# Cross-attention with an exact top-k threshold: three counting passes a tile in place of four

**Profile.** The page is one execution under the profiler, slowest core; times in us unless marked ns, Lnnn a source line. Parts: engine busy times, 40 slices in busy tenths (PEclk is TensorE's granted clock), DMA queues, the critical chain, the costliest instruction groups (busy, mean ns, idle before and its releaser), DMA issues.

```text
span 1310.2 us, 21916 instructions
## 1 busy us (share of the span) xinstructions
PE 967.2 (74%) x6024; PEld 589.5 (45%) x6024; DVE 1110.3 (85%) x3157; ACT 1093.2 (83%) x1657; POOL 829.4 (63%) x2137
## 2 busy tenths in 40 slices
PE   6863276766777777777777777776777777789897
PEld 5642143443444444444444444443444444447676
DVE  4437999999999999999999999999999999967123
ACT  1256899999999999999999999999999999962310
POOL 3065776666777777777777777777777777750102
PEclk8767566666555565555555555666555555568898
DMA  5343011111111111111111111111111111300000
GB/s 179 106 126 110 1 17 18 18 18 18 17 18 17 18 18 18 17 13 15 17 18 18 18 18 18 18 18 17 18 13 15 17 18 28 72 2 9 7 1 17
DMA packets 74011, 37.36 MB, mean 29 GB/s; under 512 B 44653, under 2 KB 67202, under 8 KB 73866
## 3 DMA queue, kind: packets, MB, share of 16 engines
q1 hardware_dynamic: 73866, 35.78, 14.1%
HBM read 27.88 MB, written 7.87 MB: 27 GB/s over the span
## 4 chain that ended last, share of the span: by engine, by line
ACT 44%; PE 19%; DVE 16%; issue 12%; DVEq 3%; POOL 3%; POOLq 3%; DMA 0%; SPq 0%; ACTq 0%
ACT signs L806 35%; ACT arena L819 7%; PE ps L1081 7%; DVE cand L1499 4%; DVE y L1493 3%; PE ps L1189 3%; PE ps L1063 3%; DVE arena L1679 2%; PE ps L1066 2%; DVEq L1496 2%; DVE drop L1708 2%; ACT parts L828 1%; PE ps L1020 1%; PE ps L979 1%; POOL trial L569 1%
## 5 line engine op out<-in xcount | busy, mean ns | idle before, releaser
L806 ACT ACTIVATE signs<-arena,trial 128x1601 int8<-128x1601 f32 x512 | 832.0, 1644 | 31.9 <-DVE arena L1679 15.2
L1063 PE MATMUL ps<-qst,kst 74*128 74x256 bf16 (+1 forms) x832 | 318.5, 389 | 172.7 <-ACT arena L819 100.7
L1066 PE MATMUL ps<-ident_b,drop 128*128 128x128 bf16 (+1 forms) x1664 | 322.4, 296 | 0.0
L1499 DVE MAX8 cand<-y 128x8 f32<-128x228 f32 (+1 forms) x896 | 279.9, 383 | 10.9 <-issue 0.9
L819 ACT ACTIVATE arena<-ps 128x512 f32<-128x512 f32 (+1 forms) x448 | 227.0, 576 | 42.6 <-PE ps L1066 41.8
L1679 DVE TENSOR_SCALAR_CACHE_REDUCE arena<-ps,shift 128x1601 f32<-128x1601 f32 x128 | 240.4, 1878 | 15.7 <-PE ps L1115 9.2
L1066 PEld LDWEIGHTS ps<-ident_b,drop 128*128 128x128 bf16 (+1 forms) x1664 | 231.3, 139 | 44.8
L1493 DVE SCALAR_TENSOR_TENSOR y<-arena,trial 128x1601 f32<-128x1601 f32 x128 | 242.4, 1894 | 2.4
L1063 PEld LDWEIGHTS ps<-qst,kst 74*128 74x128 bf16 (+1 forms) x832 | 116.0, 139 | 256.8 <-ACT arena L819 132.9
L1081 PE MATMUL ps<-arena,V_all 128*9 128x256 f32 (+1 forms) x1664 | 218.4, 603 | 17.3 <-ACT arena L819 16.5
L1115 PE MATMUL ps<-kst,qst 72*128 72x512 bf16 (+1 forms) x512 | 184.5, 510 | 34.6 <-DVE arena L1679 34.5
(11 more groups left out here) (214 smaller groups left out, 1223.2 us busy)
## 6 DMA issues: line engine op xcount, KB each, us to landing
kst<-k_parts SPq DMA_DIRECT2D x192, 75.0 KB
k_parts<-arena SPq DMA_DIRECT2D x12, 400.2 KB, 3.1
arena<-in_ctxT SPq DMA_DIRECT2D x4, 800.5 KB, 6.2
arena<-in_ctx SPq DMA_DIRECT2D x4, 768.0 KB
qst<-q_parts SPq DMA_DIRECT2D x192, 12.0 KB
qst<-tops SPq DMA_DIRECT2D x128, 0.5 KB
V_all<-in_W SPq DMA_DIRECT2D x1, 1536.0 KB
q_parts<-drop SPq DMA_DIRECT2D x18, 64.0 KB, 1.6
```

Source lines behind the costliest of these rows:

```text
L806: act.activation(signs[:, k, :], S_at(g, k), ACT.Sign, bias=trial[:, col(t)], scale=-1.0, accum_out=sgn[r % 2][:, col(t)]).then_inc(s_cnt[ ...
L1063: pe.matmul(ps_x(x)[0:m, q:q + L], kst[0:3 * PART + 2, n % HR, c * P:c * P + m], qst[0:3 * PART + 2, n % HR, :], start=True, stop=False)
L1066: mm = pe.matmul(ps_x(x)[0:m, q + t * P:q + t * P + P], drop[h * QT + t][:, c * P:c * P + m], ident_b[:], start=False, stop=(t == QT - 1))
L1499: dve.max(cand[:, k, 8 * i:8 * i + 8], y[k % 2][:, i * SEG:e])
```

**Timings so far.**

| what | value |
|---|---|
| time, median of 3 runs | 1308.99 us (1301.48 to 1310.45) |
| profiled execution: own time / span | 1311.95 us / 1310.2 us |
| TensorE busy | 967.2 us (74%) |
| VectorE busy | 1110.3 us (85%) |
| ScalarE busy | 1093.2 us (83%) |
| GpSimd busy | 829.4 us (63%) |
| counts on ScalarE (L806) | x512, 832.0 us, 1644 ns each |
| chain that ended last | ScalarE 44%, TensorE 19%, VectorE 16%, issue 12% |

**Reference program.**

```python
scores = jnp.einsum('bhqd,bhkd->bhqk', Q, K) / math.sqrt(d_k)   # Lk = 1601
topk = max(1, int(TOPK_FACTOR * Lk))                            # 800
topk_scores, topk_idx = jax.lax.top_k(scores, topk)
sm = jax.nn.softmax(topk_scores, axis=-1)
attn = jnp.zeros_like(scores).at[b_idx, h_idx, q_idx, topk_idx].set(sm)
ctx = jnp.einsum('bhqk,bhkd->bhqd', attn, V)
```

**Patch.** The fourth count of each tile goes. `third_step` no longer interpolates: from the third count it works out a bound `reach`, at or above the third trial, up to which `select` lets scores through. `order` counts, among the 24 sorted candidates, those above and those at or above the third trial, and completes the rank with that; four masks a group remain on VectorE. The steps' constants change, the exponentials on ScalarE are placed between other counts, and TensorE does one piece of scores ahead of the values instead of behind them. The core of the diff:

```diff
-AIM = 8
-LEAN = 0.2
+AIM = 7
-STIFF0, STIFF1 = 400.0, 600.0
+STEP0, STEP1, BEND, STIFF = 1.03, 0.937, 0.564, 800.0
+LEAST, STRETCH = 4.0, 1.0
...
             def third_step(g, h):
                 pool.wait_ge(s_cnt[2], G * g + (h + 1) * QT)
-                c, k = col(g * G + h * QT, QT), col(h * QT, QT)
-                pool.tensor_scalar(f_off[:, k], sgn[0][:, c], -1.0, AIMED, ALU.mult, ALU.add)
-                pool.tensor_scalar(f_lo[:], sgn[0][:, c], LEAN - 1, AIMED * (1 - LEAN), ALU.mult, ALU.add)
-                pool.tensor_scalar(f_hi[:], sgn[0][:, c], -1 - LEAN, AIMED * (1 + LEAN), ALU.mult, ALU.add)
-                pool.drain()
-                gains(f_off, h)
...
+                c, q = col(g * G + h * QT, QT), col(h * QT, QT)
+                pool.tensor_scalar(f_up[:, q], sgn[0][:, c], -STRETCH, 2 * STRETCH * (LEAST - TOPK + NK / 2), ALU.mult, ALU.add)
+                pool.drain()
+                pool.tensor_scalar(f_up[:, q], f_up[:, q], 0.0, None, ALU.max)
+                pool.drain()
                 for j in range(QT):
-                    t = g * G + h * QT + j
-                    pool.tensor_scalar(trial[:, col(t)], f_u[:, col(j)], gain[:, col(j)], goal[:, col(h * QT + j)],
+                    t, k = g * G + h * QT + j, h * QT + j
+                    pool.tensor_scalar(reach[:, col(g % 2 * G + k)], f_up[:, col(k)], unit[:, col(t)], trial[:, col(t)],
                                        ALU.mult, ALU.add).then_inc(s_thr[3], 1)
...
                 counts(s - 1, 2, 0)
                 if s >= 3:
                     exps(s - 3, 3, 6)
-                counts(s - 1, 2, 1)
                 if s >= 3:
                     exps(s - 3, 6, 9)
-                counts(s - 1, 3, 0)
+                counts(s - 1, 2, 1)
                 if s >= 3:
                     exps(s - 3, 9, 12)
                     copy_parts(s - 3, 0)
-                counts(s - 1, 3, 1)
-                if s >= 3:
                     exps(s - 3, 12, 14)
                     heads_out(s - 3, 0)
...
                 scores(s, 3)
                 if s >= 3:
+                    exps(s - 3, 9, 12)
                     values_of(s - 3, 0)
-                    exps(s - 3, 9, 12)
...
             def select(g, k):
                 t = g * G + k
-                dve.wait_ge(s_cnt[3], t + 1)
+                dve.wait_ge(s_thr[3], t + 1)
                 sc = S_at(g, k)
-                dve.scalar_tensor_tensor(y[k % 2][:], sc, trial[:, col(t)], sc, ALU.is_le, ALU.mult)
+                dve.scalar_tensor_tensor(y[k % 2][:], sc, reach[:, col(g % 2 * G + k)], sc, ALU.is_le, ALU.mult)
...
-                        dve.tensor_scalar(rank[:], sgn[1][:, col(g * G, G)], 0.5, TOPK - NK / 2 + 0.25, ALU.mult, ALU.add)
+                        dve.tensor_scalar(rank[:], sgn[0][:, col(g * G, G)], 0.5, TOPK - NK / 2, ALU.mult, ALU.add)
...
-                        if i == 0:
-                            dve.tensor_scalar(rank[:], rank[:], 2.0 ** 23, -2.0 ** 23, ALU.add, ALU.add)
                         dve.drain()
+                dve.drain()
+                level = trial[:, col(g * G, G)].unsqueeze(2).broadcast_to([P, G, NV - 1])
+                dve.tensor_tensor(hit, top[:, :, 0:NV - 1], level, ALU.is_gt)
+                dve.tensor_tensor(pick, top[:, :, 0:NV - 1], level, ALU.is_ge)
+                dve.tensor_tensor(low[:], seg8[:], top[:, :, NV - 1], ALU.max)
+                dve.drain()
+                dve.tensor_reduce(over[:], hits[:].rearrange("p k i n -> p k (i n)"), AX.X, ALU.add)
+                dve.drain()
+                dve.scalar_tensor_tensor(rank[:], over[:], 0.5, rank[:], ALU.mult, ALU.add)
                 dve.drain()
```

More of the change, by code:

```diff
@@ L96, in build @@
         top = sb("top", [P, G, NV])
-        hit = sb("hit", [P, G, NV - 1])
-        pick = sb("pick", [P, G, NV - 1])
+        hits = sb("hits", [P, G, 2, NV - 1])
+        hit, pick = (hits[:, :, i, :] for i in range(2))
         nxt = sb("nxt", [P, G])
         found, early, full, tied = (sb(n, [P, G]) for n in ("found", "early", "full", "tied"))
+        low, over = (sb(n, [P, G]) for n in ("low", "over"))
+        reach = sb("reach", [P, 2 * G])
         c_one4 = sb("c_one4", [P, G])
@@ L119, in build @@
         f_off, w_off, i_off = (sb(n, [P, G]) for n in ("f_off", "w_off", "i_off"))
-        slope, goal = sb("slope", [P, G]), sb("goal", [P, G])
         f_at = sb("f_at", [P, G])
-        f_lo, f_hi, f_u, gain = (sb(n, [P, QT]) for n in ("f_lo", "f_hi", "f_u", "gain"))
+        f_u, gain = (sb(n, [P, QT]) for n in ("f_u", "gain"))
+        f_up = sb("f_up", [P, G])
         top_w = sb("top_w", [P, G])
@@ L286, in build @@
         s_ev = sem("s_ev")
-        s_cnt = [sem(f"s_cnt{i}") for i in range(4)]
+        s_cnt = [sem(f"s_cnt{i}") for i in range(3)]
         s_thr = [sem(f"s_thr{i}") for i in range(4)]
@@ L551, in highest, with weigh @@
                 pool.tensor_tensor(top_hl[:, :, 1], top_w[:], top_hl[:, :, 0], ALU.subtract).then_inc(s_tw, 1)
-            def weigh(f, stiff):
+            def weigh(f):
                 pool.tensor_tensor(i_off[:], f, f, ALU.mult)
                 pool.drain()
-                pool.tensor_scalar(i_off[:], i_off[:], stiff, None, ALU.add)
+                pool.tensor_scalar(i_off[:], i_off[:], STIFF, 1.0 / BEND, ALU.add, ALU.mult)
                 pool.drain()
@@ L575, in after_first @@
                 pool.drain()
-                weigh(f_off[:], STIFF0)
+                weigh(f_off[:])
             def gains(f, h):
@@ L581, in gains @@
                     k = h * QT + j
-                    pool.tensor_scalar(gain[:, col(j)], f[:, col(k)], w_off[:, col(k)], 1.0, ALU.mult, ALU.add)
+                    pool.tensor_scalar(gain[:, col(j)], f[:, col(k)], w_off[:, col(k)], STEP1, ALU.mult, ALU.add)
             def second_step(g, h):
@@ L592, in second_step @@
                 pool.drain()
-                pool.tensor_scalar(gain[:], gain[:], 0.4, 2.2, ALU.max, ALU.min)
+                pool.tensor_scalar(gain[:], gain[:], 0.5, 1.8, ALU.max, ALU.min)
                 pool.drain()
@@ L598, in second_step @@
                                        ALU.mult, ALU.add).then_inc(s_thr[2], 1)
-                pool.tensor_tensor(slope[:, k], gain[:], unit[:, c], ALU.mult)
                 pool.drain()
-            def after_second(g):
-                pool.tensor_tensor(goal[:], trial[:, col(g * G, G)], unit[:, col(g * G, G)], ALU.add)
-                weigh(f_at[:], STIFF1)
             def third_step(g, h):
                 pool.wait_ge(s_cnt[2], G * g + (h + 1) * QT)
-                c, k = col(g * G + h * QT, QT), col(h * QT, QT)
-                pool.tensor_scalar(f_off[:, k], sgn[0][:, c], -1.0, AIMED, ALU.mult, ALU.add)
-                pool.tensor_scalar(f_lo[:], sgn[0][:, c], LEAN - 1, AIMED * (1 - LEAN), ALU.mult, ALU.add)
-                pool.tensor_scalar(f_hi[:], sgn[0][:, c], -1 - LEAN, AIMED * (1 + LEAN), ALU.mult, ALU.add)
+                c, q = col(g * G + h * QT, QT), col(h * QT, QT)
+                pool.tensor_scalar(f_up[:, q], sgn[0][:, c], -STRETCH, 2 * STRETCH * (LEAST - TOPK + NK / 2), ALU.mult, ALU.add)
                 pool.drain()
-                gains(f_off, h)
-                for j in range(QT):
-                    pool.tensor_scalar(f_u[:, col(j)], f_lo[:, col(j)], f_hi[:, col(j)], slope[:, col(h * QT + j)],
-                                       ALU.max, ALU.mult)
-                pool.drain()
-                pool.tensor_scalar(gain[:], gain[:], 0.4, 2.2, ALU.max, ALU.min)
+                pool.tensor_scalar(f_up[:, q], f_up[:, q], 0.0, None, ALU.max)
                 pool.drain()
                 for j in range(QT):
-                    t = g * G + h * QT + j
-                    pool.tensor_scalar(trial[:, col(t)], f_u[:, col(j)], gain[:, col(j)], goal[:, col(h * QT + j)],
+                    t, k = g * G + h * QT + j, h * QT + j
+                    pool.tensor_scalar(reach[:, col(g % 2 * G + k)], f_up[:, col(k)], unit[:, col(t)], trial[:, col(t)],
                                        ALU.mult, ALU.add).then_inc(s_thr[3], 1)
@@ L630, in judge @@
                 t4 = thr[:, col(g * G, G)]
-                pool.tensor_tensor(early[:], top[:, :, 1], trial[:, col(g * G, G)], ALU.subtract)
+                pool.tensor_tensor(early[:], low[:], trial[:, col(g * G, G)], ALU.subtract)
                 pool.tensor_tensor(full[:], seg8[:], t4, ALU.subtract)
@@ L694, in search_starts @@
                 pool.tensor_scalar(by_t(unit), s, SLOPE, None, ALU.mult)
-                pool.tensor_scalar(by_t(nunit), s, -SLOPE, None, ALU.mult)
-                pool.tensor_scalar(by_t(base), s, SHIFT + SLOPE * AIMED, None, ALU.mult)
+                pool.tensor_scalar(by_t(nunit), s, -SLOPE * STEP0, None, ALU.mult)
+                pool.tensor_scalar(by_t(base), s, SHIFT + SLOPE * STEP0 * AIMED, None, ALU.mult)
                 pool.tensor_scalar(by_t(trial), s, SHIFT, None, ALU.mult)
@@ L715, in _ @@
```

(15 more changed lines are left out.)

**Effect.** The edit cost 2.2% of the run time.

The changed kernel takes 1334.43 us (median of 4 runs, 1333.63 to 1336.19); the kernel before took 1305.88 us beside it (median of 4, 1301.48 to 1310.45). The ratio is 1.022, with a 95% interval of 1.0176 to 1.0264: slower by about 28.5 us.

The account below looks back on a forecast made before the run. The prediction took VectorE as sole limiter: 33.39 + 1.0 = 34.4 us a group, 0.6 above today's period, +17 us over some 29 groups, less some 2 us in the tail: 1324 us against 1309, range 1306 to 1340.

Parts of the forecast that it names:

- VectorE's floor: VectorE's own period with nothing to wait for: 33.39 us a group, rising to 34.4 us with the change.
- ScalarE would leave the path: Losing four of sixteen counts a group, some 6.5 us, ScalarE would need about 27.5 us a group and stop limiting.
- The added work lies on the path: The longer ordering sits in VectorE's order of work, ahead of a group's last eviction, and so lengthens the path.
- Its size: Instructions added to VectorE's ordering, with drains and less the rounding that goes: 1.0 us more a group.
- the sum over the comparison results: In VectorE's ordering, the added sum over 184 elements: about 0.28 us, as one over 112 took 0.20.
- The two comparisons: In VectorE's ordering, two added compares of 4x23: about 0.4 us together, as two products of 128 elements took 0.49.
- The present slack: VectorE's spare time in the kernel before: about 0.4 us a group, between its 33.39 us floor and 33.82 us period.
- The start and the tail: Start held by the key projections, gaining nothing; tail giving back some 2 us through ScalarE's earlier normalisation copies.
- The way to the other side: Added operations overlap to about 0.3 us, VectorE runs at 33.7 us a group, tail a round shorter: about 1303 us.

**Why the direction was right and the size too small.**

The main cause of the measured 28.5 us is the longer ordering on VectorE: five small added instructions a group that complete the rank. Taken out of the changed kernel by itself it gave 39.4 us back (1334.43 to 1295.01 us); put into the kernel before by itself it cost 24.6 us (1313.66 to 1338.28 us), and landed within 4 us of the changed kernel. (The changed kernel was timed in the first set of runs alone, where the kernel before took 1305.88 us and not 1313.66, so the 39.4 and the 4 us are good to some 8 us.) The removed count could not pay for it, because VectorE's own work already filled nearly the whole of a group's period of 33.80 us: with three counts and the old length of ordering the kernel took 1295.01 us, 18.7 under the 1313.66 us of the kernel before on the same chip.

- **VectorE's floor.** The prediction read it from an early stretch in which the chain of waits ran through VectorE alone, 33.39 us a group. Right: with one count fewer and the ordering short, the mean period is 33.35 us. That ScalarE would leave the path was right too: its share of the chain that ended last fell from 44% to 2%.
- **The added work lies on the path.** Right. Between the changed kernel and the one with its five added instructions removed, the ordering differs by 1.18 us and the mean period by 1.19 us.
- **Its size.** The prediction said 1.0 us more a group; the ordering grew by 1.10 us (5.66 to 6.76). The step that failed is the sum over the comparison results: it was put at 0.28 us, by a reduction taken to run over 112 elements in 0.20 us. That row, "128x4 f32<-128x28 f32", is 28 elements a partition in all, not four times 28. A reduction of 184 elements took 0.345 us, 0.07 us of the 0.10 that were missing. The two comparisons were foreseen well: 0.42 us together against 0.4.
- **The present slack.** The prediction let 0.4 us a group of the addition vanish in waits, since the profiled execution of the kernel before had a period of 33.8 us. Between the two profiled executions that is what happened: of 1.10 us more ordering the period, from one group's reading of the repair count to the next, grew by 34.54 - 33.80 = 0.74 us, 21.5 us over 29 groups, where 0.6 and 17 us were forecast. But the profiled execution of the kernel before took 1311.95 us, 6.1 us above the median of its kernel, and that of the changed kernel 1336.19 us, only 1.8 us above its own. The forecast took its slack from an execution slower than the median run and set the sum on a median; 4.3 of the 28.5 us lie there. That the slack of the median run was smaller is argued and not shown, as its periods were not recorded.
- **The start and the tail.** The start was said to gain nothing, the tail 2 us. The last two periods and what follows gave back 1.6 us. The first group's reading of the repair count came 4.2 us later (157.87 against 153.63 us). Of that 1.1 is the first long ordering. Another 2.4 us do not belong to the change: the kernel with the five instructions removed has the same instructions up to the first ordering and began it at 138.76 us, the changed kernel at 141.16, the kernel before at 138.01. The cause of the last 0.7 us is open.
- **From 15 to 28.5 us.** The distance is thus 4.5 us in the 29 periods, 4.2 at the start, 0.4 in the tail and 4.3 between the profiled executions and the medians. The mechanism was right; that the time came out inside the stated range, 10 us above the forecast, is owed to the width of the range, as no allowance was made for the start or for the choice of the execution.
- **The way to the other side** was that the added instructions overlap down to 0.3 us. They did overlap each other, the second comparison beginning 0.17 us after the first of 0.26, but the steps that depend on one another, with drains between, did not: each began 0.07 to 0.08 us after the end of the one before, and the whole took 1.23 us.

The Trainium skill, in VectorE: DVE Perf Modes, section The TRN2 errata, says that a VectorE operation that reads from SBUF is slowed by a fixed cost per instruction and not by a constant factor. The trace agrees that most of a small operation's time does not go with its size: an operation on four elements took 0.16 us, a comparison of 92 elements 0.25 us. The Trainium skill, in Perfetto Trace Analysis, section Identifying the Most-Contended Engine, says to work first on the engine with the highest occupancy. Between 600 and 800 us that was ScalarE, with 194.2 us against VectorE's 190.2; the runs bear it out only up to the second engine's floor, at 18.7 us for 211 us of counts removed (832.0 to 621.0 us).

Why the kernel before left its floor in part of its groups can be read only so far. From 187 to 320 us, where its periods were near 33.4 us, the granted TensorE clock was 0.62 on the mean, and ScalarE hardly waited before its exponentials (0.1 us in 133 us). From 592 to 728 us, where they were near 34.0 us, the clock was 0.50, the lower of its two levels (1.2 and 2.4 GHz); ScalarE waited 3.9 us in 136 us for TensorE, and VectorE in turn about 0.5 us a group for its scores. The clock does not settle it alone: from 320.7 to 387.6 us two groups took 33.39 and 33.58 us at a clock of 0.50, and two others took 34.10 and 34.28 us at 0.60. With the fourth count gone VectorE no longer waits for its scores; in the kernel before with the five instructions added it does not either, so lengthening VectorE's work is enough to remove that wait. Whether the clock or ScalarE's fullness comes first was not tried.

**What to carry to other kernels.**

When two engines are both near full, look for the shortest period in which one of them runs without a wait: that floor, and not the mean, says what taking work from the other can bring and what new work will cost. Between the two kernels with three counts, in which VectorE waited for nothing, the added work came back in the period in full: 1.18 us in the ordering, 1.19 in the period. Here the other engine's relief was worth 18.7 us, and 1.2 us of small instructions a group took back twice that. Short dependent steps with a drain between them ran one after another here, five in 1.23 us. To put them on an engine with room, or where the saturated engine would otherwise wait, is the thing to try next; no run here did.

**What the runs showed of the hardware.**

The runs of the kernels that VectorE paces throughout lay closer together. From the lowest to the highest of four runs it was 2.6 us in the changed kernel, 3.0 in the changed kernel without the five added instructions and 4.8 in the kernel before with them added, against 9.0 us (four runs) and 9.7 us (seven runs) in the two sets of the kernel before. The granted TensorE clock was also higher in them. Between 600 and 800 us it was 0.50 in the kernel before, the lower level throughout, with TensorE busy for 153.7 us. In the others it was a mean between the two levels: 0.60 in the changed kernel (135.3 us busy), 0.62 in the changed kernel without the five instructions (138.4 us) and 0.59 in the kernel before with them (136.2 us).
